# A two-layer graph network: front stages moved one step apart, and layer products from rounded parts

### Which function is being tuned?

```python
h = jnp.maximum(_layernorm(x, axis=-1), 0.0)
def gat_conv(h, src, dst, W, al, ar, residual):
    feat = (h @ W).reshape(N, H, D)
    el = jnp.sum(feat * al, axis=-1)
    er = jnp.sum(feat * ar, axis=-1)
    e = jax.nn.leaky_relu(el[src] + er[dst], NEG_SLOPE)
    emax = jax.ops.segment_max(e, dst, num_segments=N)
    ex = jnp.exp(e - emax[dst])
    denom = jax.ops.segment_sum(ex, dst, num_segments=N)
    a = ex / denom[dst]
    msg = feat[src] * a[:, :, None]
    rst = jax.ops.segment_sum(msg, dst, num_segments=N)
    if residual:
        rst = rst + h.reshape(N, H, D)
    return jax.nn.elu(rst).reshape(N, H * D)
h = gat_conv(features, src, dst, W1, al1, ar1, residual=False)
h = gat_conv(h, src, dst, W2, al2, ar2, residual=True)
...
x = x + h                       # then layernorm, relu, message network on the same edges
msg_input = jnp.concatenate([node_i, node_j, edge_features], axis=-1)
...
u = jax.nn.relu(update_input @ uW1 + ub1)
updated = u @ uW2 + ub2
```

### What was edited?

In the front stage the statistics, the normalization, the turning, the products and their evacuation of one tile are set in steps T, T-3, T-4, T-5, T-6, T-7, T-8 and T-9 in place of T to T-3; the turned tile has two banks in place of one; the small statistics are worked two tiles at a time; the lead of the normalization over the ranking goes from 10 tiles to 7 and the row ring from 18 to 16. The layer products run on fp32r parts: activations and weights are split in a high and a low part, and three products of parts replace one fp32 product. The row of keys, in both rankings, comes from keys transposed once, as two fp16 products, in place of a diagonal matrix that ScalarE made for each tile. In the second stage the same parts come in, the pair's turning and products stand three steps apart, and the stores stand behind by 12 and 6 pairs in place of 6 and 4.

```diff
-RING = 18
+RING = 16
-LEAD = 10
+LEAD = 7
...
+        w2s = [fb(f"w2_{part}", [P, KD, FWIDE], F32R) for part in ("hi", "lo")]
+        keyT = fb("keyT", [TILES, 2, 2, P], F16)
...
-            hT = t_("hT", [P, 2, KD, P])
+            hT = [t_(f"hT_{part}", [P, 2, 2, KD, P], F32R) for part in ("hi", "lo")]
...
-            hT_ps, F_ps = ps_in(c, "a_hT"), ps_in(c, "a_F")
+            hT_ps, F_ps = [ps_in(c, f"a_hT{k}") for k in range(2)], ps_in(c, "a_F")
...
+                    def low_h(t):
+                        s = t % 2
+                        dve.wait_ge(hi_made, t + 1)
+                        dve.scalar_tensor_tensor(hT[1][:, s, :, :, :].rearrange("p q k e -> p (q k e)"), hT_ps[s][:, :], 0.0,
+                                                 hT[0][:, s, :, :, :].rearrange("p q k e -> p (q k e)").bitcast(F32),
+                                                 ALU.max, ALU.subtract).then_inc(lo_made, 1)
...
+                    def norm_step(T, between, after):
+                        if T % 2 == 1 and 0 <= T - 3 < TILES:
+                            invert_root(T - 3)
+                        if T < TILES:
+                            stats(T)
+                        between()
+                        dve.drain()
+                        if T % 2 == 1 and 0 <= T - 3 < TILES:
+                            shift(T - 3)
+                        if T < TILES:
+                            join_stats(T)
+                        after()
...
-                    for T in range(LEAD, TILES + LEAD + 1):
-                        r = T - LEAD - 1
-                        if T <= TILES:
-                            invert_root(T - 1)
-                        if T < TILES:
-                            stats(T)
-                        if 0 <= r < TILES:
-                            counts(r)
-                        if T - LEAD < TILES:
-                            src_onehot(T - LEAD)
-                        dve.drain()
-                        if T <= TILES:
-                            shift(T - 1)
-                        if T < TILES:
-                            join_stats(T)
-                        if 0 <= r < TILES:
-                            put(r)
+                    for T in range(LEAD, TILES + LEAD + 4):
+                        r = T - LEAD - 2
+
+                        def rank_and_low():
+                            if 0 <= r < TILES:
+                                counts(r)
+                            if 0 <= T - 7 < TILES:
+                                low_h(T - 7)
+                            if T - LEAD < TILES:
+                                src_onehot(T - LEAD)
+
+                        def put_pair():
+                            if 0 <= r < TILES and r % 2 == 1:
+                                put(r - 1)
+
+                        norm_step(T, rank_and_low, put_pair)
...
-                        act.activation(diag[:, s, :], ident[:, :], ACT.Copy, scale=keyf[:, 0, t:t + 1]).then_inc(diag_made, 1)
...
-                    for T in range(TILES + LEAD):
+                    for T in range(TILES + LEAD + 4):
+                        if 0 <= T - 9 < TILES:
+                            evac_f(T - 9)
                         if 0 <= T - LEAD < TILES:
                             rank(T - LEAD)
-                        if 3 <= T <= TILES + 2:
-                            evac_f(T - 3)
-                        if 1 <= T <= TILES:
-                            apply(T - 1)
-                        if T < TILES:
-                            root(T)
-                        if 1 <= T <= TILES:
-                            evac_h(T - 1)
+                        if 0 <= T - 4 < TILES:
+                            apply(T - 4)
+                        if T % 2 == 0 and 0 <= T - 2 < TILES:
+                            root(T - 2)
+                        if 0 <= T - 6 < TILES:
+                            high_h(T - 6)
...
-                        for k in range(KD):
-                            pe.matmul(F_ps[:, 0:FROW], hT[:, 0, k, :], w1a[:, k, :], start=(k == 0), stop=False, skip_group_check=True)
-                        for k in range(KD):
-                            mm = pe.matmul(F_ps[:, SC:SC + HEADS], hT[:, 1, k, :], w1r[:, k, :], start=False,
-                                           stop=(k == KD - 1), skip_group_check=True)
+                        for w_part, h_part in PARTS:
+                            for k in range(KD):
+                                pe.matmul(F_ps[:, 0:FROW], hT[h_part][:, s, 0, k, :], w1s[w_part][:, k, :],
+                                          start=((w_part, h_part) == PARTS[0] and k == 0), stop=False, skip_group_check=True)
+                        for w_part, h_part in PARTS:
+                            for k in range(KD):
+                                mm = pe.matmul(F_ps[:, SC:SC + HEADS], hT[h_part][:, s, 1, k, :], w1rs[w_part][:, k, :], start=False,
+                                               stop=((w_part, h_part) == PARTS[-1] and k == KD - 1), skip_group_check=True)
...
-                        pe.wait_ge(diag_made, t + 1)
-                        pe.matmul(keyrow_ps[s], ones[:, :], diag[:, s, :], start=True, stop=True).then_inc(picked, 1)
+                        if t >= 1:
+                            pe.wait_ge(tile_read, t)
+                        for part in range(2):
+                            mm = pe.matmul(keyrow_ps[s], ident16[0:TILES, t:t + 1].to_broadcast([TILES, P]), keyT[:, 0, part, :],
+                                           start=(part == 0), stop=(part == 1))
+                        mm.then_inc(picked, 1)
...
+                    def norm_part(T):
+                        if 0 <= T - 5 < TILES:
+                            turn(T - 5)
+                        if 0 <= T - 8 < TILES:
+                            products(T - 8)
...
-                    staged(PAIRS, (store_f2, 6), (store_h, 4), (load_f, 0))
+                    staged(PAIRS, (store_f2, 12), (store_h, 6), (load_f, 0))
...
-                    EARLY = 40
+                    EARLY = 58
...
+                    def low_h(G_):
+                        s = G_ % 2
+                        dve.wait_ge(hi_made, G_ + 1)
+                        dve.tensor_tensor(hT[1][:, s, :, :].rearrange("p j e -> p (j e)"), hT_ps[s][:, :],
+                                          hT[0][:, s, :, :].rearrange("p j e -> p (j e)").bitcast(F32), ALU.subtract).then_inc(lo_made, 1)
 
-                    for T in range(PAIRS + 5):
+                    for T in range(PAIRS + 9):
...
-                        if 2 <= T < PAIRS + 2:
-                            elu(T - 2)
-                        if 5 <= T:
-                            copy_er(T - 5)
+                        if 3 <= T < PAIRS + 3:
+                            elu(T - 3)
+                        if 6 <= T < PAIRS + 6:
+                            low_h(T - 6)
+                        if 9 <= T:
+                            copy_er(T - 9)
...
-                    for T in range(PAIRS + 4):
+                    for T in range(PAIRS + 6):
+                        if 6 <= T:
+                            for j in range(2):
+                                evac_f2(2 * (T - 6) + j)
                         if T < PAIRS:
                             exp_r(T)
-                        if 2 <= T < PAIRS + 2:
-                            for j in range(2):
-                                evac_h(2 * (T - 2) + j)
                         if 3 <= T < PAIRS + 3:
-                            for j in range(2):
-                                evac_f2(2 * (T - 3) + j)
+                            high_h(T - 3)
...
+                    for T in range(PAIRS + 3):
+                        if T < PAIRS:
+                            turn(T)
+                        if T >= 3:
+                            products(T - 3)
```

More of the change, by code:

```diff
@@ L175, in build @@
             w1r = t_("w1r", [P, KD, HEADS])
-            dst_hi = t_("dst_hi", [P, TILES, NODE_TILES], F16)
-            dst_lo = t_("dst_lo", [P, TILES, P], F16)
+            w2a = t_("w2a", [P, KD, FWIDE])
+            w1s = [t_(f"w1_{part}", [P, KD, FROW], F32R) for part in ("hi", "lo")]
+            w1rs = [t_(f"w1r_{part}", [P, KD, HEADS], F32R) for part in ("hi", "lo")]
+            onehots = t_("onehots", [P, TILES * (NODE_TILES + P) // 2])
+            dst_hi = onehots[:, 0:TILES * NODE_TILES // 2].bitcast(F16).rearrange("p (t n) -> p t n", t=TILES)
+            dst_lo = onehots[:, TILES * NODE_TILES // 2:].bitcast(F16).rearrange("p (t n) -> p t n", t=TILES)
+            AV_AT = TILES * NODE_TILES // 2 - 6 * D
+            av = onehots[:, AV_AT:AV_AT + 4 * D].rearrange("p (a d) -> p a d", a=4)
+            prod = onehots[:, AV_AT + 4 * D:AV_AT + 6 * D].rearrange("p (k d) -> p k d", k=KD)
             row = t_("row", [P, RING, EROW])
@@ L202, in build @@
             pre_ps, tot_ps = pick_ps
-            rank_ps = [ps_in(c, f"a_rank{k}") for k in range(2)]
```

(137 more changed lines are left out.)

91 lines of the change are left out of this document (43 added, 48 removed).

### What does the profiler show before the change?

One profiled execution on the slowest core, in us unless ns is written; L12 is line 12 of the kernel. 1 busy time (PEld: TensorE's weight loads), 2 busy tenths in 40 slices (PEclk: granted clock), 3 DMA queues, 4 the chain that ended last, 5 costly groups with the idle time before them and its releaser, 6 DMA issues. The chain is left out here.

```text
span 3653.6 us, 57723 instructions
## 1 busy us (share of the span) xinstructions
PE 2855.5 (78%) x17421; PEld 2450.4 (67%) x17421; DVE 2503.0 (69%) x7238; ACT 1647.2 (45%) x3649; POOL 1553.3 (43%) x1490
## 2 busy tenths in 40 slices
PE   6666666654667800039999999999999999999999
PEld 3555554532444500039999998899999999999998
DVE  7333333336667997846666665888888889888887
ACT  3333333323445622224444443555555555555554
POOL 4333333317305767542333230544444444444443
PEclk8777777766889955569999999999999999999999
DMA  4444444323557734422222221333333333333332
GB/s 109 152 154 148 151 141 146 114 47 95 156 156 114 80 95 148 155 70 77 82 82 78 74 87 52 98 92 93 93 96 92 91 93 94 94 91 91 94 93 69
DMA packets 304795, 378.00 MB, mean 103 GB/s; under 512 B 100598, under 2 KB 242138, under 8 KB 303398
## 3 DMA queue, kind: packets, MB, share of 16 engines
q1 hardware_dynamic: 230870, 250.81, 22.4%
q0 software_dynamic: 73808, 125.88, 13.6%
HBM read 314.89 MB, written 194.32 MB: 139 GB/s over the span
## 5 line engine op out<-in xcount | busy, mean ns | idle before, releaser
L1726 POOL DMA_INDIRECT u_gb<-GS,u_idx x391 | 392.9, 1005 | 777.2 <-ACT u_gb L1816 710.4
L1884 PE MATMUL u_O_ps<-low,u_uT_hi 128*128 128x256 f32 x3128 | 429.2, 279 | 0.0
L1863 PE MATMUL u_U_ps<-low,u_hT_hi 128*128 128x512 f32 x1564 | 429.1, 396 | 0.0
L1884 PEld LDWEIGHTS u_O_ps<-low,u_uT_hi 128*128 128x128 f32 x3128 | 392.8, 188 | 0.0
L1447 POOL DMA_INDIRECT m_xin<-Xfull,m_idx x196 | 199.8, 1019 | 423.1 <-ACT m_xn L1568 359.8
L1836 ACT ACTIVATE u_xn<-u_xt,u_nmr,u_rstd 128x256 f32<-128x256 f32 x391 | 214.1, 594 | 333.5 <-DVE u_nmr L1766 331.2
L1863 PEld LDWEIGHTS u_U_ps<-low,u_hT_hi 128*128 128x128 f32 x1564 | 294.4, 188 | 71.1
L358 DVE SCALAR_TENSOR_TENSOR f_junk<-ps_a_pick,a_dst_hi 128x391 f32<-128x391 f32 x98 | 55.5, 566 | 387.3 <-PE ps_a_rank L543 387.3
L1784 DVE SCALAR_TENSOR_TENSOR u_uT_lo<-u_uT_ps,u_uT_hi 128x512 fp32r<-128x512 f32 x391 | 252.0, 686 | 88.5 <-ACT u_uT_hi L1842 84.9
L511 PE MATMUL ps_a_hT<-ident,a_xn 128*128 128x128 f32 x392 | 94.6, 386 | 249.8 <-ACT a_xn L451 249.8
L1842 ACT ACTIVATE u_uT_hi<-u_uT_ps 128x512 fp32r<-128x512 f32 x391 | 212.5, 596 | 154.3 <-PE u_uT_ps L1874 148.9
(11 more groups left out here) (351 smaller groups left out, 7349.7 us busy)
## 6 DMA issues: line engine op xcount, KB each, us to landing
Xfull<-in_x SPq DMA_DIRECT2D x20, 2500.0 KB, 10.2
u_xt<-Xfull SPq DMA_DIRECT2D x195, 256.0 KB
out_dram<-u_ot SPq DMA_DIRECT2D x195, 256.0 KB, 2.8
GS<-m_gs SPq DMA_DIRECT2D x49, 512.0 KB, 4.4
F<-b_high SPq DMA_DIRECT2D x49, 260.0 KB, 3.0
b_fring<-by_dst SPq DMA_DIRECT2D x49, 256.0 KB, 3.6
H<-b_h SPq DMA_DIRECT2D x49, 256.0 KB, 3.1
b_fring<-H SPq DMA_DIRECT2D x49, 256.0 KB, 2.8
```

The source lines that it names most:

```text
L1726: pool.indirect_dma_start(out=gb[:, s, j, :], out_offset=None, in_=GS, in_offset=bass.IndirectOffsetOnAxis(ap=idx[:, s, j:j + 1], axis=0), ...
L1863: mm = pe.matmul(U_ps[j][:, :], hT[h_part][:, k, j * P:(j + 1) * P], uw1[w_part][:, k, :], start=((w_part, h_part) == PARTS[0] and k == 0) ...
L1884: mm = pe.matmul(O_ps[:, j * D:(j + 1) * D], uT[u_part][:, j, m, :], uw2[w_part][:, m, :], start=((w_part, u_part) == PARTS[0] and m == 0) ...
```

### How fast was the old version?

| | us |
|---|---|
| time, median of 3 runs | 3653.1 (3651.22 to 3660.03) |
| time of the profiled execution | 3655.3 |
| its span | 3653.6 |
| TensorE matmul busy | 2855.5 (78%) |
| VectorE busy | 2503.0 (69%) |
| ScalarE busy | 1647.2 (45%) |
| GpSimd busy | 1553.3 (43%) |

### What was predicted before the run?

It took the busiest engine to bound the front step once the ring was gone, at 4.8 us. Front stage 235 us (270 less 35) plus layer-two loop 35 us: 3653 less 270, near 3385 us, range 3280 to 3510.

### What happened to the run time?

Change in run time: -7.5%.

| | before | after |
|---|---|---|
| time, median | 3652.81 us (3651.22 to 3660.03) | 3378.58 us (3376.35 to 3382.09) |
| span of the profiled execution | 3653.6 | 3374.6 |
| mean granted TensorE clock | 0.872 | 0.899 |

The ratio of after to before is 0.9247, with a 95% interval of 0.9231 to 0.9263. The two spans differ by 279.0 us. First and last start times of single instructions, read from the two traces, say in which stage. A weighing is VectorE's product of a row with its weight (`b_val`), a place its computing of a rank (`b_place`); each row of the table starts where the one above it ends.

What follows compares the result with a forecast made beforehand.

Steps and rivals of the forecast that it cites:

- The named wait: Front stage: ScalarE's move of the turned tile waits 305.6 us for the products before it, since there is one hT.
- a ring of waits inside the step: Front stage: waits inside each 7.8 us step, not a full engine, set its length; the change removes them.
- scaling and turning waiting on one another in one step: Front stage: row statistics, scaling and turning wait on one another in the same step; no separate size given.
- twelve one-pass products: Front stage: replacing eight half passes, they keep TensorE's busy 5.1 us a step about equal.
- The step after: Front stage: busiest engine sets the new step, 4.8 us; TensorE 3.6 to 5.1 us as its clock rises.
- way to the slow side: Front stage: TensorE at half clock, gathers slow under DMA share near 1, steps 8 us, 3670 us; slower 0.04.
- The charge of 35 us: Front stage: some 35 us lost to added low-part work, the longer pipeline and the smaller lead.
- 270 us from the steps: Front stage: 91 steps save about 3.0 us each, 270 us, before deductions.
- The pair loop: Layer-two loop: longer lags free 86.9 us of load waits, subtraction adds 49 times 0.69 us; gain 35 us.
- The ranking by `src`: Second ranking: key rows from transposed keys shorten ScalarE and TensorE, but VectorE bounds, so no gain.

### Why was the prediction right in the sum, and where its steps missed?

**The main cause.** In before, VectorE's count and shift, ScalarE's normalization, TensorE's turning and products, and the picking that VectorE's next count waits for were one closed chain of about 7.5 us, because a tile was turned in the same step in which it was normalized. Moving the turning, with the products and moves behind it, one step behind the normalization opens it: with this edit alone the kernel took 3406.42 us against 3660.18 for the kernel before, and a step fell from 7.77 to 5.27 us. Of the 279.0 us between the two spans, 242.9 lie in the front stage, where this happened, and 37.5 net in the pair loop and the gap behind it (46.9 less 9.4).

**The named wait was the wrong one.** The prediction read a ring of waits inside the step, which held (its 7.8 us a step measured 7.77, though 247 matmuls at 19 to a step are 13.0 steps and not 12.8), and put in its first place that ScalarE's move of the turned tile waited 305.6 us for the products, since there was one buffer. A second buffer alone took that wait away and left the time where it was (ratio 0.9996, 0.9987 to 1.0006). The move had slack: the pick of its step does not read the moved tile. The part that carried the ring was in what was named beside it, scaling and turning waiting on one another in one step. The link that closes the ring was not named: VectorE's count waited 387.3 us for the pick that TensorE makes behind the turning and the products. A long wait had been taken for a link of the chain.

**The arithmetic was rightly priced at nothing.** The prediction said that twelve one-pass products would keep TensorE about as busy as eight half passes. With the new schedule and the old arithmetic in the front stage the kernel took 3377.19 us, against 3378.58 us for the whole change, with overlapping intervals of the ratio. TensorE was then busy for 63.34 us in 100 with the old arithmetic and 72.28 with the new, at nearly the same step, so "about as busy" was a little low, and it cost no time. With the new arithmetic and the old schedule the kernel took 3737.84 us, 2.1% above before: there TensorE's part is on the chain, and it got longer (5.8 us for 4.8 in the steps near 404 us).

**The step after was mis-sized, by its limit.** The prediction let the busiest engine set the new step, with TensorE's clock rising towards 1.00, and took 4.8 us. It measured 5.23 us, with TensorE busy to 72% at a clock of 0.79. What held 0.7 us of it was a rival that the prediction had only as its way to the slow side, gathers delayed by transfers: not by a full DMA share (0.66 there) but by bursts. In pieces of 625 KB for each step in place of 2500 KB for every fourth, the same copy let the step fall to 4.52 us and the kernel to 3310.34 us, below what the prediction had forecast for the change. The kernel before had the same copies, and its gathers of `dst` rows took up to 9.8 us beside them, but VectorE did not wait for a gather once: the longer step had hidden them.

On the page titled DMA: Bandwidth & Descriptors, section Queues, rings and completion order, the Trainium skill says that a DMA engine with work from several queues takes turns between them packet by packet. By that rule a gather beside a large copy is slowed and not shut out, and the packets in the trace of after agree: between 251 and 260 us, inside one copy, 80 packets of the copy's queue moved (2.56 MB) and 137 of the queue of gathers and scatters (0.45 MB). In its effect the slowing came close to shutting out: of the 57 gathers that were issued while a copy ran, and whose landing was recorded, none landed more than 0.2 us ahead of the copy.

**The charge of 35 us did not come.** The prediction took 270 us from the steps and gave 35 back for the added low-part work, the longer pipeline and the smaller lead, 235 in all. With the measured step, 91 steps save about 2.5 us each, some 230 us, and the stage got shorter by 242.9 us: nothing was given back. The low-part work cost the stage nothing: without it, in the new schedule, the last scatter started at 557.2 us, and with it at 557.3. A step gain too large and a charge too large nearly cancelled, so it was partly luck that 3385 us came so close to 3378.58.

**The pair loop was right.** The prediction put 35 us on loads that stood in the queue behind stores, less the subtraction. With the stores 12 and 6 pairs behind the loads in place of 6 and 4, as the only change to the kernel before, the loop was 67.8 us shorter and the kernel took 3590.36 us; less 49 subtractions of 0.68 us on VectorE (33 us) that leaves 35 us. In the whole change the loop got 46.9 us shorter and the gap behind it 9.4 us longer. Whether the later ELU or the turning and products three steps apart brought the other 12 us of the loop was not tried.

**Two small terms were missed.** The ranking by `src` got 7.0 us shorter where nothing was forecast. Layer two's pass got 10.9 us longer, in a part that the prediction did not speak of. It is as long or longer where the kernel has the second stage of after (269 us with the old front arithmetic, 269 us with the small copies) and takes 252 to 256 us where it has that of before, with the stores set further back or not, so it belongs to that stage's other changes. It lies in one wait, VectorE's for its scatters to `Xfull`: 15.9 us there in before, 26.0 in after, 29.4 and 30.1 in the two kernels with 269 us. Why these scatters landed later was not tried.

### What carries over to other kernels?

Read a step's timeline before naming its limit: follow the chain from one occurrence of an instruction to the next, and what lies beside it, however long its wait, is worth nothing. Where engines hand one tile to one another inside a step, moving one hand-over to the next step can be worth more than any cheaper arithmetic; a closed loop needs to be cut only once. Once it is open, look for what it had hidden, and spread background copies evenly over the steps, as a burst stalls a gather that has little slack.

### What was not expected of the hardware?

With the new products in the old schedule TensorE ran at a clock of 0.50 between 200 and 300 us with 67.89 us busy in 100, where the kernel before had 0.71 with 66.33. So the busy share alone does not tell which level is granted, and replacing products can lower the clock under everything else that TensorE does in that stage: the same four matmuls that turn a tile took 1.11 us there and 0.67 us in before.

The copy of `x` moved the same bytes in pieces of 625 KB as in pieces of 2500 KB. Between 200 and 300 us the rate of all transfers rose from 227 to 262 GB/s, as the steps that pace them got shorter (5.23 to 4.52 us), but the mean DMA share rose more, from 0.66 to 0.84, as the packets did, from 3658 to 4610. So with the smaller pieces the DMA engines were busy longer for a byte, and the kernel was faster all the same.
